# Cross attention: one of a unit's two heads is scaled on ScalarE, the other on Pool

## The edit

Pool's `scale(n)` keeps head 0. ScalarE gets a `scale(n)` of its own, an activation with the function Copy and the share as a per-partition factor, for head 1. On ScalarE it stands between keep_turned(n) and softmax(n + 2), as scale(n + 1), and scale(0) stands between softmax(0) and softmax(1). The semaphore `p_scaled`, which counted both heads, becomes one for each head; whoever waited for it waits for the head or heads concerned.

```diff
--- before.py
+++ after.py
@@ -692,7 +692,7 @@
         max_ready = sem("max_ready")
         p_ready = sem("p_ready")
         share_ready = sem("share_ready")
-        p_scaled = sem("p_scaled")
+        p_scaled = [sem(f"p_scaled{i}") for i in range(2)]
         t_full = [sem(f"t_full{i}") for i in range(2)]
         t_kept = [sem(f"t_kept{i}") for i in range(2)]
         attended = sem("attended")
@@ -801,9 +801,8 @@
 
                 def scale(n):
                     pool.wait_ge(share_ready, n + 1)
-                    for i in range(2):
-                        s = pr[:, n % 3, i, :]
-                        pool.tensor_scalar(s, s, share[:, n % 4, i:i + 1], None, ALU.mult).then_inc(p_scaled, 1)
+                    s = pr[:, n % 3, 0, :]
+                    pool.tensor_scalar(s, s, share[:, n % 4, 0:1], None, ALU.mult).then_inc(p_scaled[0], 1)
 
                 for n in range(TOTAL):
                     scale(n)
@@ -856,7 +855,7 @@
 
                 def turn(n):
                     for i in range(2):
-                        pe.wait_ge(p_scaled, 2 * n + i + 1)
+                        pe.wait_ge(p_scaled[i], n + 1)
                         if n >= 1:
                             pe.wait_ge(t_kept[i], n)
                         for k in range(LT):
@@ -962,11 +961,16 @@
                 def softmax(n):
                     act.wait_ge(max_ready, n + 1)
                     if n >= 4:
-                        act.wait_ge(p_scaled, 2 * (n - 3))
+                        act.wait_ge(p_scaled[0], n - 3)
                     for i in range(2):
                         s = pr[:, n % 3, i, :]
                         act.activation(s, s, ACT.Exp, bias=nmx[:, n % 3, i:i + 1], accum_out=total[:, n % 4, i:i + 1])\
                             .then_inc(p_ready, 1)
+
+                def scale(n):
+                    act.wait_ge(share_ready, n + 1)
+                    s = pr[:, n % 3, 1, :]
+                    act.activation(s, s, ACT.Copy, scale=share[:, n % 4, 1:2]).then_inc(p_scaled[1], 1)
 
                 def keep_turned(n):
                     p, t = divmod(n, LT)
@@ -1026,11 +1030,14 @@
                 for i in range(NKV, len(FIRST), 2):
                     keep_first(i)
                 softmax(0)
+                scale(0)
                 softmax(1)
                 for n in range(TOTAL + 8):
                     b, u = divmod(n, UNITS)
                     if n < TOTAL:
                         keep_turned(n)
+                    if n + 1 < TOTAL:
+                        scale(n + 1)
                     if n + 2 < TOTAL:
                         softmax(n + 2)
                     if LT <= n < TOTAL + LT and n % LT == LT - 1:
@@ -1077,7 +1084,8 @@
                 def invert(n):
                     dve.wait_ge(p_ready, 2 * n + 2)
                     if n >= 4:
-                        dve.wait_ge(p_scaled, 2 * (n - 3))
+                        dve.wait_ge(p_scaled[0], n - 3)
+                        dve.wait_ge(p_scaled[1], n - 3)
                     dve.reciprocal(share[:, n % 4, :], total[:, n % 4, :]).then_inc(share_ready, 1)
 
                 def keep_turned(n):
```

## The computation

```python
q, k, v = x @ w_q[h], ctx @ w_k[h], ctx @ w_v[h]          # per head h
s = where(mask, -1e30, q @ k.T / 8)                       # 512 x 512
p = exp(s - s.max(-1)) / exp(s - s.max(-1)).sum(-1)       # softmax
o = concat_h(p @ v) @ w_o + b_o                           # then add ctx, layer norm, add x
```

## Baseline

| | |
|---|---|
| median of 3 runs | 3144.95 us (3137.61 to 3148.63) |
| the profiled execution | 3168.02 us, span 3166.2 us |
| mean granted clock of TensorE | 0.932 of full speed |
| TensorE busy, share of the span | 2754.7 us, 87% |
| VectorE | 1866.0 us, 59% |
| ScalarE | 1332.6 us, 42% |
| Pool | 1339.6 us, 42% |
| the cross attention's units | about 1085 to 1730 us |

### One profiled run, no edit

How to read it: one execution, slowest core, us unless ns; L and a number is a source line. 1 busy time by engine, 2 the same in 40 slices (tenths; PEclk the granted TensorE clock), 3 DMA queues, 4 the chain that set the end, 5 groups by cost and what they waited for, 6 DMA issues and landing times. The chain is left out here.

```text
span 3166.2 us, 33070 instructions
## 1 busy us (share of the span) xinstructions
PE 2754.7 (87%) x11378; PEld 1519.3 (48%) x11378; DVE 1866.0 (59%) x3117; ACT 1332.6 (42%) x2339; POOL 1339.6 (42%) x723
## 2 busy tenths in 40 slices
PE   6889989988977899999998679999579999787698
PEld 2333433433423334434343657777435455566487
DVE  0899999999997456656555302222336666465323
ACT  2566466566552455555444111111135655223132
POOL 0888888888887266565566120000310000200030
PEclk8999999999999999999999789999789997999599
DMA  4022022022020400000000510111210000200020
GB/s 192 1 113 82 33 113 91 24 113 107 8 106 25 176 14 4 21 4 1 7 1 8 245 60 31 34 34 36 70 38 1 1 1 1 81 8 1 1 95 27
DMA packets 54739, 158.93 MB, mean 50 GB/s; under 512 B 5568, under 2 KB 33472, under 8 KB 42416
## 3 DMA queue, kind: packets, MB, share of 16 engines
q1 hardware_dynamic: 50240, 143.31, 12.1%
q0 software_dynamic: 4336, 13.50, 1.2%
HBM read 135.56 MB, written 21.23 MB: 50 GB/s over the span
## 5 line engine op out<-in xcount | busy, mean ns | idle before, releaser
L196 POOL TENSOR_TENSOR m_h<-m_h,m_bc 128x1024 f32<-128x1024 f32 x256 | 622.6, 2456 | 111.1 <-DVE m_h L458 110.7
L458 DVE TENSOR_TENSOR_SCAN m_h<-m_da,m_h 128x1024 f32<-128x1024 f32 x256 | 578.3, 2276 | 46.7 <-ACT m_da L370 46.1
L264 PE MATMUL m_psy<-m_h,m_ident 128*128 128x512 f32 x1024 | 510.8, 628 | 88.3 <-POOL m_h L196 88.3
L806 POOL TENSOR_SCALAR c_pr<-c_pr,c_share 128x512 f32<-128x512 f32 x256 | 399.1, 1572 | 295.4 <-DVE c_share L1081 294.8
L370 ACT ACTIVATE m_da<-m_dt,m_a_neg 128x511 f32<-128x511 f32 x512 | 330.9, 681 | 187.2 <-DVE m_h L458 179.9
L264 PEld LDWEIGHTS m_psy<-m_h,m_ident 128*128 128x128 f32 x1024 | 194.8, 197 | 366.5 <-issue 223.3
L445 DVE TENSOR_TENSOR m_h<-m_dtx,m_bc 128x1024 f32<-128x1024 f32 x192 | 231.5, 1206 | 1.8
L968 ACT ACTIVATE c_pr<-c_pr,c_nmx 128x512 f32<-128x512 f32 x256 | 182.5, 715 | 42.0 <-DVE c_nmx L1075 37.5
L863 PE MATMUL c_psT<-c_ident,c_pr 128*128 128x128 f32 x1024 | 153.5, 287 | 48.4 <-POOL c_pr L806 47.7
L863 PEld LDWEIGHTS c_psT<-c_ident,c_pr 128*128 128x128 f32 x1024 | 111.3, 143 | 158.7 <-POOL c_pr L806 102.5
L1376 POOL DMA_INDIRECT e_up<-y_dram,e_slot x32 | 31.3, 979 | 368.4 <-DMA y_dram<-e_buf 359.0
(11 more groups left out here) (313 smaller groups left out, 4550.0 us busy)
## 6 DMA issues: line engine op xcount, KB each, us to landing
m_bc<-bc_dram SPq DMA_DIRECT2D x32, 2048.0 KB, 7.3
e_up<-in_up SPq DMA_DIRECT2D x8, 1024.0 KB
e_down<-in_down SPq DMA_DIRECT2D x8, 1024.0 KB
xs_dram<-c_blank POOLq DMA_DIRECT2D x1, 4992.0 KB, 30.0
e_buf<-xs_dram SPq DMA_DIRECT2D x39, 128.0 KB, 2.1
y_dram<-e_buf SPq DMA_DIRECT2D x39, 128.0 KB, 1.7
h_w<-in_w SPq DMA_DIRECT2D x2, 2048.0 KB, 13.8
m_taps<-in_taps SPq DMA_DIRECT2D x1, 2560.0 KB, 12.1
```

Of the source, the lines that this page charges most:

```text
L196: pool.tensor_tensor(hq, hq, bc[:, 1, NP * s:NP * (s + 1), :], ALU.mult).then_inc(p_ready, 1)
L264: mm = pe.matmul(bank, ident[:], h[:, n % HB, e, :], start=False, stop=(s == NG - 1 and e == NP - 1))
L458: dve.tensor_tensor_scan(flat, decay, flat, 0.0, ALU.mult, ALU.add).then_inc(scanned, 1)
L806: pool.tensor_scalar(s, s, share[:, n % 4, i:i + 1], None, ALU.mult).then_inc(p_scaled, 1)
```

## Forecast, written ahead of the run

TensorE was taken to pace cross attention, waiting on Pool's L806. Terms 27 + 1 + 1.7 + 4.1 - 1.5 - 2 = 30 us off 3144.95 gave 3115; forecast 3107 to 3123 (0.52), whole range 3097 to 3135.

## Timing with the edit

The kernel now needs 1.3% less time.

The changed kernel takes 3102.3 us (median of 4 runs, 3101.65 to 3108.57) against 3146.4 for the kernel before (4 runs, 3137.61 to 3148.63): ratio 0.987, 95% interval 0.985 to 0.989. Run once more it took 3102.95 (5 runs) against 3139.4, ratio 0.990 (0.988 to 0.992). So some 36 to 44 us, 1.0 to 1.3%, where 30 us were forecast.

A forecast was written before the change was run, and what follows sets the result against it.

The forecast's parts named there:

- What bounds the kernel: Cross attention: TensorE paces the stage, busy 598.4 of 645 us; 47.7 us of its idle time waits for Pool's L806.
- Second-head waits, 31 us: TensorE's 36 waits for Pool's second head in cross attention all go: 27.4 us, plus 3.3 measured between instruction starts.
- The scaling at 0.70 us: ScalarE's new per-partition scaling of a 128x512 tile takes 0.70 us, bounds 0.59 and 0.72; second head ready near 3.8.
- What comes back, 4 us: Where stalls follow each other, between 1631 and 1654 and in the stage's first light units, 2 us off the gain each.
- VectorE beside Pool, 1 us: In two batches Pool's L814 starts one L806 earlier and overlaps VectorE's L1154 less: about 1 us gained together.
- The clock: Half-clock stretches after stalls near 1368, 1541, 1668 and 1689 partly go: +1.7 and +4.1 us, less 1.5 for new falls.
- ScalarE's queue, 2 us: ScalarE's scaling ahead of the exponentials makes it late by some tenths in some of 32 light units: 2 us charged.
- a sign of being wrong: VectorE's L1081 in cross attention waiting for ScalarE's exponentials, listed among what would show the forecast wrong; no size given.
- The sum: Whole kernel: 27 + 1 + 1.7 + 4.1 - 1.5 - 2 = 30 us gained, all from cross attention.
- slower: Rival: ScalarE's factor-copy forces two table loads per cross-attention unit, 110 us slower, 3255; chance 0.02.
- Falls of the clock at new places: Rival: ScalarE paces cross attention's light units, or one-piece gaps bring new clock falls; gain 10 to 22 us; chance 0.21.
- The clock gives more: Rival: all three big cross-attention stalls stay short enough, no new fall; gain 38 to 52 us, 3093 to 3107; chance 0.20.

## Afterwards

### Why the prediction was right

**What bounds the kernel.** Right: the waits that named L806 were the lever. Cross attention lost 32.4 us, where TensorE had 46.6 idle.

**Second-head waits, 31 us.** Right, and to the last one: 36 waits, 27.4 us by their modelled ends, became none. "At most 0.9 us" was a little low for two of them, which were 0.97 (at 1103.61 and 1111.49).

**The scaling at 0.70 us.** It is 0.722, a hair over the upper bound of 0.72 taken from the exponential, which itself now takes 707 ns. The light unit's second head is ready 3.7 us after the scores (predicted 3.8) and its pair takes 3.09 and 3.60 us (predicted 3.1 and 3.7).

**What comes back, 4 us.** Right in kind, too small: first-head waits rose by 7.8 us, from 20.3 to 28.1, where I took them to stay and took 4 off elsewhere. The largest new ones are 2.97 at 1106.8, where ScalarE had two table loads to do (2.18 there without the scaling), and 3.19 at 1682, where Pool's bias addition lay full length beside VectorE's L1162 (3.89 us):

```profile
1674.72 3.89 DVE L1162 TENSOR_SCALAR x_rows<-x_rows,c_n_mv,c_n_std 128x256 f32<-128x256 f32 x4
...
1675.62 2.39 POOL L813 TENSOR_TENSOR c_res<-c_res,c_rows 128x1024 f32<-128x1024 f32 x1
```

This second one is the change's own doing, and the forecast missed it. In the kernel before, the addition of that last batch started at 1701.58, when VectorE's four (1698.98 to 1701.76) were all but over, and TensorE waited 1.39. The earlier start of Pool's addition, which I had counted only as a gain, moved it onto them. With the addition after unit 21 this wait is 1.27.

**VectorE beside Pool, 1 us.** This is the term that was mis-sized. The mechanism was right and the changed kernel's two units near 1363 and 1527 confirm it: L1162 fell from 3.67 to 2.50 us, the waits from 2.05 to 0.92 (2.3 us for both), and with that the clock held (6.6 us more by my price of 3.3 a fall). I gave a quarter of the 1.57 us by which Pool starts earlier; as one VectorE instruction lasts until the addition is over, it was 1.13 of them, nearly three quarters, at each place. Moving the bias addition alone, in the kernel before, is worth 8.4 us of the stage. I gave these places 1 + 3.3 us (the contention, and half of two falls) and they gave 8.6, that is 10.0 less the 1.4 of their second-head waits (0.52 and 0.88).

**The clock.** +1.7 + 4.1 - 1.5 = 4.3 was forecast. Half-clock time in the stage fell from 27.2 to 13.6 us, worth some 6.8 us. The two stretches at 1368 and 1542 went. I had given that half a chance because the second-head wait would go out of each stall; the runs put it on the first-head wait. With the bias addition moved in the kernel before, the first-head wait is gone, the second-head wait of 0.88 is still there, and the clock holds. At these two places it fell in both profiles of the kernel before (2.05 to 2.07 us of waiting) and in none of the eight others (0.92 or less). The one at 1668 went too, as forecast. The one at 1689 stayed (now at 1663.6, behind a wait of 1.98), and a new one came at 1107. The length of one stall does not settle it, though: in the changed kernel the clock held after the wait of 3.19 at 1682, and with the bias addition after unit 21 it held after the 2.97 at 1107.08, a wait after which it fell in the changed kernel. What decides between such cases these runs do not show.

**ScalarE's queue, 2 us.** Some 4 by the kernel without its scaling, 5 to 6 if that kernel's extra fall of the clock is taken out. It shows where it was said to: VectorE waits 4.1 us in 5 places for the exponentials (1.9 in 2 before), two of them 0.39 at 1104.90 and 0.65 at 1673.83. The forecast named this as a sign of being wrong; it is there, but small.

**The sum.** Waits at the turn 47.7 to 28.1, so 19.6 less; half-clock 6.8; and the 1.02 instead of 0.89 for a full second-head wait, 25 x 0.13 = 3.3. That is 29.7 of the 32.4. Most of the rest can be read from start to start in TensorE's timeline. In the kernel before, the second head's turn starts late at eleven more places, by 0.10 to 0.26 us each and 1.9 us in all, too little for the view of waits. From the first turn's start to the second's the change saves 35.0 us over the 128 units, and 7.6 come back ahead of the first turn; with the 6.8 of the clock that makes 34.2. Against it stand places that grew with no wait at a turn, above all one unit in each of two batches (5.01 to 5.41 us, and 5.01 again without ScalarE's scaling). The turns at half clock are counted in two of these terms, so the account closes to about 1 us and not better.

Against the 30 forecast the stage gave 32. The clock gave 6.8 where 4.3 was forecast. Beside it the stage gained 25.6, where 26 was forecast (27 + 1 - 2), and in that two errors cancel: the second heads gave some 35 and not 31, and some 9 came back where 5 was forecast (4 and 2, less 1). That this part was hit within 1 us is luck; that the second heads' waits would all go is not. The medians say 36 and 44, and the changed kernel's 3102.3 and 3103.0 lie below the 3107 to 3123 of the forecast, inside the 3097 to 3135 of the whole range. The rest of the 36 to 44 lies outside cross attention, and what it is stays open. In the profiles, stages that the change doesn't touch differ between executions by several us, causal attention by up to 20 (421.8 to 441.4).

**The rivals.** No table load came (slower, out). Falls of the clock at new places came once. "The clock gives more" is what happened at two of its three places, and the first median (3102.3) lies in its 3093 to 3107; but its stage gain of 32 lies in the forecast's 22 to 38.

### What to carry to other kernels

When one engine does two pieces that are consumed one after the other, the second's extra wait is its duration less the consumer's work on the first (here 1.56 less 0.66 us). Giving it to an engine that idles removed that wait whole, and only the wait for the first remained. Then hand the earlier-ready piece to the consumer first: that two-line edit was worth another 8 us of the stage. And before pricing a stall as another engine's lateness, look at what runs beside that engine: here the dearest stall was contention, and at its two places the clock held once the wait was 0.92 us or less in place of 2.05. An engine that gets faster also starts its next work earlier; look at what that will then lie beside, at every place where it occurs and not at the dearest alone.

### What the runs showed that I had not expected

VectorE's four 128x256 fp32 L1154 (SBUF to SBUF, two per-partition operands) take 1.76 us with Pool at rest, 2.62 while Pool scales (1287.04 in the kernel before), 3.67 to 3.89 while Pool adds two tiles, where one of the four takes 2.32 or 2.33. In the ten profiles 19 of these instructions take over 1 us, and each ends 0.15 us after Pool's addition. Pool's own addition hardly notices (2.36 to 2.47). The same four on `yo` average 640 ns each in the kernel before, 639 with the bias moved and 445 in the changed one, where Pool has one scaling beside them in place of two. The Trainium skill (GPSIMD Engine Reference, Specifications) says that the two share SBUF interfaces and contend when the VectorE instruction is in a 2-port mode or has two inputs in SBUF. These runs agree with the sharing (1.76 us against 3.67); L1154 has one tensor as its input, and no run here shows its mode.

A stage that no edit touched, the expert layer, took 508.4 us in one profiled execution and 467.3 to 469.0 in the nine others. One profile's span is no measure of a change of 1%.
